# A graph attention layer: the transposed probability blocks written to DRAM in one transfer and read back in one, with the keys taken at a stride of four

### What is the reference?

```python
nx = _layernorm(x, ln1_g, ln1_b)
q = (nx @ Wq + bq).reshape(B, S, HEADS, HEAD_DIM)      # k and v likewise
scores = jnp.einsum('bqhd,bkhd->bhqk', q, k) / np.sqrt(HEAD_DIM)
scores = jnp.where(adj_mask[:, None, :, :], scores, NEG)
attn = jax.nn.softmax(scores, axis=-1)
out = jnp.einsum('bhqk,bkhd->bqhd', attn, v).reshape(B, S, H)
x = x + (out @ Wo + bo)
nx = _layernorm(x, ln2_g, ln2_b)
return x + jax.nn.gelu(nx @ W1 + b1, approximate=False) @ W2 + b2
```

### Which lines change?

The scratch tensor keeps its shape. Before, its axes stood for block of keys, key in the block, block of queries, and heads with queries; four writes per graph, one from each quarter of the partitions, put the data there in pieces of 1 KB, and one read took 4 KB for each partition. Now the same axes hold block of queries, key in the block, block of keys, and heads with queries. One write per graph puts each partition's 4 KB down in one piece, and one read gathers four pieces of 1 KB for each partition. So that key 4k+b lands on partition 4k+b, the VectorE transpose takes each block from keys with a stride of four elements. The semaphore of a write now rises by 16 per graph instead of 64.

```diff
@@ turn_probs
                 hold_for(sp, blocks_ok, blocks, sp_passed)
                 wait(sp, pe_pv, attended)
-                for a in range(R):
-                    sp.dma_start(blocks_dram[j, :, :, a, :].rearrange("b k f -> k b f"),
-                                 prob_blocks[a * D:(a + 1) * D, j % 2, :, :, :].rearrange("k b h q -> k b (h q)")
-                                 ).then_inc(blocks_out[j], 16)
-                wait(sp, blocks_out[j], i * 64 + 64)
+                sp.dma_start(blocks_dram[j].rearrange("a k b f -> (a k) (b f)"),
+                             prob_blocks[:, j % 2, :, :, :].rearrange("p b h q -> p (b h q)")).then_inc(blocks_out[j], 16)
+                wait(sp, blocks_out[j], i * 16 + 16)
...
-                sp.dma_start(pT[:, j, :, :, :].rearrange("p a h q -> p (a h q)"),
-                             blocks_dram[j].rearrange("b k a f -> (b k) (a f)")).then_inc(pT_in[j], 16)
+                sp.dma_start(pT[:, j, :, :, :].rearrange("p a h q -> p a (h q)"),
+                             blocks_dram[j].rearrange("a k b f -> (k b) a f")).then_inc(pT_in[j], 16)
@@ prob_squares
                 if j < 2:
-                    wait(dve, blocks_out[j + 2], i * 64)
+                    wait(dve, blocks_out[j + 2], i * 16)
                 else:
-                    wait(dve, blocks_out[j - 2], i * 64 + 64)
+                    wait(dve, blocks_out[j - 2], i * 16 + 16)
                 dve.transpose(prob_blocks[:, j % 2, :, :, :],
-                              prob[:, j, :, :].rearrange("p h (b k) -> p b h k", b=R)).then_inc(blocks_ok, 1)
+                              prob[:, j, :, :].rearrange("p h (k b) -> p b h k", b=R)).then_inc(blocks_ok, 1)
```

### What does the profiler show before the change?

How to read it: one execution, slowest core, us unless ns; L and a number is a source line. 1 busy time by engine, 2 the same in 40 slices (tenths; PEclk the granted TensorE clock), 3 DMA queues, 4 the chain that set the end, 5 groups by cost and what they waited for, 6 DMA issues and landing times.

```text
span 803.5 us, 19616 instructions
## 1 busy us (share of the span) xinstructions
PE 698.4 (87%) x5820; PEld 600.3 (75%) x5820; DVE 467.1 (58%) x2147; ACT 516.8 (64%) x1560; POOL 456.1 (57%) x508
## 2 busy tenths in 40 slices
PE   4747499898998989899898989999898989989798
PEld 3546469687786968788796968778696878879597
DVE  4563756657475665747565665746566574756330
ACT  3442767667586866768586766758686676858533
POOL 2340665665766566576666566576656657666543
PEclk9857699999999999999999999999999999999999
DMA  8035251634425261533526163442526153341600
GB/s 251 5 87 165 79 160 48 199 88 144 147 85 163 69 207 58 173 118 115 149 83 192 47 198 88 144 147 85 163 69 209 56 174 116 109 152 46 191 27 27
DMA packets 86547, 96.99 MB, mean 121 GB/s; under 512 B 18433, under 2 KB 78081, under 8 KB 86529
## 3 DMA queue, kind: packets, MB, share of 16 engines
q1 hardware_dynamic: 83440, 96.63, 40.0%
q10 hardware_dynamic: 3088, 0.14, 0.3%
HBM read 54.80 MB, written 41.94 MB: 120 GB/s over the span
## 4 chain that ended last, share of the span: by engine, by line
DMA 29%; PE 28%; SPq 14%; ACT 12%; DVE 9%; issue 7%; POOL 1%; ACTq 0%; DVEq 0%; POOLq 0%
DMA blocks_dram<-prob_blocks 21%; PE ps L280 20%; SPq L210 9%; ACT prob L553 8%; DMA pT<-blocks_dram 7%; DVE prob L720 3%; DVE prob_blocks L737 2%; PE ps L338 2%; SPq L203 2%; ACT L553 2%; SPq L217 2%; PE ps L351 1%; ACT kT L541 1%; DMA g2c<-in_L_gnn_ln_g 1%; PE ps L386 1%
## 5 line engine op out<-in xcount | busy, mean ns | idle before, releaser
L553 ACT ACTIVATE prob<-prob,row_min 128x128 f32<-128x128 f32 x512 | 197.9, 392 | 5.4 <-DVE row_min L720 5.2
L978 POOL TENSOR_TENSOR h_lo<-prob,h_hi 128x512 fp32r<-128x512 f32 x128 | 162.6, 1292 | 63.3 <-ACT h_hi L571 62.5
L967 POOL TENSOR_TENSOR prob<-prob,inv_sum 128x512 f32<-128x512 f32 x128 | 131.9, 1042 | 113.6 <-DVE inv_sum L728 111.5
L384 PE MATMUL ps<-w_hi,h_hi 128*128 128x256 f32 x512 | 147.1, 287 | 0.0
L386 PE MATMUL ps<-w_hi,h_lo 128*128 128x256 f32 x512 | 144.2, 282 | 0.1
L385 PE MATMUL ps<-w_lo,h_hi 128*128 128x256 f32 x512 | 144.0, 281 | 0.0
L720 DVE CUSTOM_DVE_ANT_0 prob<-ps,mask 128x128 f32<-128x128 f32 x512 | 112.2, 284 | 39.5 <-PE ps L338 36.8
L280 PE MATMUL ps<-x2T_hi,w_hi 128*128 128x512 f32 x256 | 111.3, 435 | 10.0 <-ACT x2T_hi L535 8.2
L559 ACT CAST oT_hi<-ps 128x256 fp32r<-128x256 f32 x64 | 23.9, 374 | 128.6 <-PE ps L351 128.6
L280 PE MATMUL ps<-x2T_hi,w_lo 128*128 128x512 f32 x256 | 101.7, 397 | 0.0
L566 ACT ACTIVATE prob<-ps,ff_bias 128x512 f32<-128x512 f32 x128 | 88.3, 690 | 18.2 <-PE ps L280 17.6
(11 more groups left out here) (85 smaller groups left out, 1429.5 us busy)
## 6 DMA issues: line engine op xcount, KB each, us to landing
blocks_dram<-prob_blocks SPq DMA_DIRECT2D x256, 128.0 KB, 3.0
pT<-blocks_dram SPq DMA_DIRECT2D x64, 512.0 KB, 3.8
x_in<-in_x SPq DMA_DIRECT2D x16, 512.0 KB, 3.6
x_res<-in_x SPq DMA_DIRECT2D x32, 256.0 KB, 3.5
out<-y_out SPq DMA_DIRECT2D x64, 128.0 KB, 3.6
pT<-in_L_gnn_W SPq DMA_DIRECT2D x2, 1024.0 KB, 10.0
adj_in<-in_adj SPq DMA_DIRECT2D x16, 64.0 KB, 3.2
stage_a<-in_L_gnn_Wq SPq DMA_DIRECT2D x1, 256.0 KB, 5.8
```

What stands on the lines that cost most here:

```text
L384: pe.matmul(ps[:, bank, 0:H], h_hi[:, f, rows], w2_hi[:, f, :], start=(f == 0), stop=False)
L553: last = act.activation(prob[:, j, h, :], prob[:, j, h, :], ACT.Exp, bias=row_min[:, j, h:h + 1], scale=-1.0, accum_out=row_sum[:, j, h:h ...
L967: nc.gpsimd.tensor_tensor(prob[:, j, hs, :], prob[:, j, hs, :], inv_sum[:, j, hs].unsqueeze(2).broadcast_to([P, R, S]), ALU.mult).then_inc ...
L978: nc.gpsimd.tensor_tensor(h_lo[:, f, :], h_f32[:, f, :], h_hi[:, f, :], ALU.subtract).then_inc(h_lo_ok, 1)
```

### How long did it take before?

| | |
|---|---|
| median of 3 runs | 804.53 us (802.94 to 804.67) |
| the profiled execution | 805.26 us, span 803.5 us |
| TensorE clock granted | 0.966 of full speed |
| TensorE matmul busy | 698.4 us (87%) |
| VectorE busy | 467.1 us (58%) |
| ScalarE busy | 516.8 us (64%) |
| GpSimd busy | 456.1 us (57%) |
| DMA packets | 86547, 96.99 MB, mean 121 GB/s |
| chain that ended last, largest shares | write of the blocks 21%, L280 matmuls 20%, issues at L210 9%, exponentials 8%, read of the blocks 7% |
| weight loads of `attend` waiting for the read, 250 to 700 us | 42.3 us in 39 waits, longest 1.6 us |
| issues of the fourth read, in two successive trips | at 389.69 and 435.38 us |

### What did the forecast say?

The prediction took SyncE's queue, not TensorE, as the bound. One write's 2.0 us a trip, less 0.6 us for the strided transpose, left 1.4 us over about 14 trips, 20 us: 785 us, range 770 to 804 us.

### What happened to the run time?

The kernel now needs 2.2% more time.

The kernel became slower: 822.11 us (median of 4 runs, 819.42 to 826.0) against 804.6 us (4 runs) before. The ratio is 1.0219, with a 95% interval of 1.0193 to 1.0245. The profiled execution took 819.42 us, its span was 817.6 us, and the granted clock of TensorE was 0.964 of full speed, as good as the 0.966 before, so the clock is not the cause.

What follows compares the result with a forecast made beforehand.

Steps and rivals of the forecast that it cites:

- That SyncE's queue and not TensorE bounds the kernel around the change: Around the change, four graphs pass one per 5.5 us; about 1.1 us per graph can be won before TensorE binds.
- That 1 KB pieces could move from the write to the read at no cost: In the graphs' writes and reads, packets stay as many; 512 KB in 1 KB pieces needs 3.6 us.
- The strided transpose, charged with 0.6 us a trip: On VectorE, 1.23 us each before; only the first graph's lies on the chain, 0.6 us charged for possible slowing.
- The gain of one write, put at 2.0 us a trip: In SyncE's queue, one issue replaces four: 0.6 us gained for three graphs, 0.2 us for the first.
- The prediction's bound for the shared stretches: Where writes overlap a read, 1.18 MB at 360 GB/s takes 3.3 us against 4.2: at most 0.9 us gained.
- The way to the slower side that the prediction named: Gathering reads land 0.5 us later, transpose adds 1.2 us on the chain: trip loses 0.7 us, 814 us; slower 0.11.
- the one row on the load of x: Profile row cited for the read's price: a transfer of 512 KB in 1 KB pieces needs 3.6 us.

### Why was the prediction wrong?

The change made the kernel 2.2% slower, 822.1 against 804.6 us. The main cause is two losses that it brings together. The read that gathers each partition's 4 KB in four pieces of 1 KB costs 3.2%: with the old transpose put back, the changed kernel took 808.8 us with this read and 783.8 us with a read in one piece of 4 KB. The transpose with a stride of four costs 1.7%: with it alone the kernel went from 802.7 to 817.5 us. The single write gains 2.5% (802.7 to 783.8 us, with the 4 KB read and the old transpose) and is outweighed. The sum 1.7 + 3.2 - 2.5 is 2.4%, against 2.2% measured for all three. The price of the read is itself a difference of two of these kernels, so this sum tests only that the stride and the transfers add up.

**That SyncE's queue and not TensorE bounds the kernel around the change: right.** Every shift in the chain of transpose, write and read moved the whole. A trip, one pass of the loop over four graphs, went from 45.97 to 47.05 us, and the eight kernels that were timed lie in the order of their trip times but for one pair whose trips are 0.14 us apart. With the quicker read the kernel went down to 783.8 us, so TensorE's own work was not the floor there.

**That 1 KB pieces could move from the write to the read at no cost: this is the step that failed.** The prediction argued that the packets stay as many, and that 512 KB in 1 KB pieces need 3.6 us, as the load of the input x does. Its sum had no term for the read. The packets do stay as many: both pages count 59648 of 512 B to 2 KB (78081 less 18433 before, 75008 less 15360 after). But in the traces the gathered read lands after 4.2 us where the read in 4 KB pieces landed after 3.8. That counts four times in a trip: once at its end, where the next stage waits for the fourth read (fourth read to next first write 25.95 us against 25.41 with the 4 KB read), and three times between graphs, where the next write is issued while the read is still moving (from the issue of a graph's write to that of its read, graphs two to four took 4.46, 4.87 and 4.82 us against 4.20, 4.37 and 4.52). Together a trip is 1.83 us longer (46.36 against 44.53), and some 14 to 16 trips make 26 to 29 us, against 25 us measured. The rates show where the read loses. This is the DMA view of the kernel with the new transfers and the old transpose, 435 to 440 us in slices of 0.125 us (above, the mean busy share of the DMA engines in tenths; below, the rate); its fourth read was issued at 435.14 us:

```profile
DMA  0000000003412447634656999999999999666642
GB/s 0 0 0 0 0 0 0 0 0 74 74 66 98 139 106 188 164 123 139 172 131 205 393 393 393 377 393 393 369 377 377 377 328 328 221 246 246 221 156 74
```

The same view of the kernel with the 4 KB read, 423 to 428 us, fourth read issued at 423.70 us:

```profile
DMA  0000000000000999949628779998999759976676
GB/s 33 33 0 0 0 0 0 0 0 0 0 0 0 262 131 295 229 66 131 164 98 262 262 262 426 393 426 336 369 336 336 270 197 254 238 156 172 205 262 238
```

Read in 1 KB pieces, the data comes at 66 to 205 GB/s for 13 slices (1.6 us) before the rate reaches 393; in 4 KB pieces it starts at up to 295 GB/s and is above 390 after 11 slices (1.4 us), having moved more on the way. Only the beginning is slow; both then reach 393 GB/s and more. In the slow stretch of the 1 KB read the DMA engines are busy for between 10 and 80% of each slice, where with the 4 KB read 8 of the first 11 slices show 70% or more: the engines wait for something, and no view says for what. The distance between the pieces is not the reason: with the four pieces of 1 KB taken from one 4 KB row, 512 bytes apart, the read landed after 4.3 us and the kernel took 812.1 us.

The load of x in the same trace as the first view, issued at 398.83 us and shown from 398.7 to 403.7 us, has the same slow start, but a shorter one:

```profile
GB/s 0 0 0 0 0 0 0 0 0 74 98 147 57 115 188 295 352 369 393 385 377 393 393 357 267 258 240 206 187 239 279 352 303 229 139 107 16 0 0 0
```

It stays at 57 to 188 GB/s for 6 slices (0.75 us) instead of 13, which is about the 0.6 us by which it lands sooner. So its 3.6 us was no price for the read of the blocks, though the pieces have the same size and lie equally far apart. Why the start is slow, and why it lasts longer for the blocks, no run here settles. Those bytes have just been written, which is not so for x, and a store of 128 KB is issued 0.6 us behind the read; neither difference was tried.

**The strided transpose, charged with 0.6 us a trip: the mechanism right, the size too small.** It takes 2.04 us instead of 1.23, and the first graph's lies on the chain in full: with the stride alone the trip grew by 0.71 us, all of it between the fourth read and the next first write (25.43 to 26.21), and the kernel by 1.7%, 13 us, where the prediction had 14 trips of 0.6 us, 8 us. The other three transposes hide behind the queue with the old transfers. In the changed kernel the second delays its write: from the first read to the second write it is 1.62 us, against 1.35 with the same transfers and the old transpose. But that later write is answered sooner, after 4.02 us instead of 4.46, probably because more of the read before it has passed. From first read to second read the strided kernel is not slower (5.64 against 5.81 us), so the second transpose stands on the chain and yet costs nothing.
The Trainium skill, in "SBUF — State Buffer", section "Door 1: The DMA port swizzle", says that SBUF is served in lines of 16 bytes and that an access which crosses into a new line pays a penalty. A step of four fp32 elements is exactly such a line per element. The trace agrees in direction and gives the size that the page does not: 1.65 times as long. The same note names 4 fp32 as how far one can stride "for free"; a step of four was not free here. No run tried another step, so that the lines are the reason is not shown.

**The gain of one write, put at 2.0 us a trip: a gain was there, but smaller, and in another graph.** The prediction gave 0.2 us to the first graph and 0.6 us to each of the others, because closing the gaps between four issues should help where the DMA engines are shared. Measured with the 4 KB read and the old transpose, a trip gained 1.44 us (45.97 to 44.53). From write to read the first graph gained 1.01 us (3.61 to 2.60), the second 0.26, the third and fourth nothing (4.39 to 4.37, 4.51 to 4.52). Behind a read, the time of the four issues passes while the read moves. Where nothing else runs, four writes, each from a quarter of the partitions, are slow: in 4 KB pieces they ran at 147 to 311 GB/s and took 3.47 us, one write at 393 to 426 and 2.60 us. The prediction's bound for the shared stretches rested on rates of 250 to 370 GB/s in some six slices of eight; its rows show five such slices behind the first read and four behind each of the next two.
The Trainium skill, in the same section of "SBUF — State Buffer", says that partitions 0 to 31 reach only 8 of the 16 ports of SBUF towards the DMA engines, and sets their limit at about 218 GB/s. The trace of before agrees with that size. Its DMA view from 415 to 425 us, in slices of 0.25 us, shows 189 to 233 GB/s, 210 in the mean, over the first five full slices of the first graph's four writes. The spacing of the issues was not the limit there: 128 KB issued every 0.45 us (four in 1.79 us) would be about 290 GB/s. The view:

```profile
GB/s 0 0 0 16 205 213 189 233 209 352 246 242 176 16 0 0 0 0 82 213 311 344 262 279 246 262 291 377 352 357 311 320 320 234 143 16 0 0 0 0
```

**The way to the slower side that the prediction named** was a gathered read that lands 0.5 us later for every graph and a transpose that takes 1.2 us more on the chain, with 814 us as the outcome. It was the right story, with a chance of 0.11. The read's delay was close (0.4 to 0.5 us), the transpose's too high (0.8 us), and so was the gain of the write that it set against them (2.0 us, measured 1.44). Its sum does not come out, either: four reads of 0.5 us and 1.2 us for the transpose, less the 2.0 us, make 1.2 us a trip and about 821 us; the 0.7 us stated follows only if three reads are counted. That 821 us would lie so near to the measured 822 us is in part luck, since two of its terms were too high and stand on opposite sides. What spoke against this way was the one row on the load of x.

### What carries over to other kernels?

When a transfer's layout is turned, ask which side ends up with the small pieces, and price that side by its own kind of transfer in its own place in the queue; an equal number of packets is not an equal time. Where writes and reads follow one another on the chain, the late landing of a read is paid once by its reader and again by each transfer queued behind it. A stride added to save a DMA is work on the engine that feeds the DMA, and if that engine stands before the first transfer of a stage, what the stride adds there comes back in full (0.80 us here, 0.78 us in the trip). And a transfer cut by quarters of the partitions can be slow through its shape; here it showed only where nothing else ran.

### What did the runs show of the hardware?

- A VectorE transpose of 128x1024 fp32 in blocks of 32x32 took 1.23 us with neighbouring elements as its input and 2.04 us with elements four apart (64 transposes, 2.00 to 2.08 us with the stride alone).
- The read of the 512 KB of blocks from DRAM, right after their write, landed after 3.8 to 3.9 us in pieces of 4 KB and after 4.2 to 4.3 us in pieces of 1 KB, whether the pieces lay 128 KB or 512 bytes apart. The load of x, also 512 KB in 1 KB pieces 128 KB apart, landed after 3.6 to 3.7 us.
- A write of 512 KB from SBUF to DRAM with nothing beside it was answered after 2.60 us as one transfer over 128 partitions, and after 3.47 us as four transfers over 32 partitions each, both in pieces of 4 KB; four transfers in pieces of 1 KB took 3.61 us.
